# The four experts of layer 3 as one batch in place of two pairs

## The diff under test

All four experts form one batch: per normalisation one chain of inverse roots over 16 columns in place of two chains over 8. On TensorE the transposes of an expert are followed by the second product of the one before it; on ScalarE the Relu of an expert comes after the normalisation of the next. The product of the routing weights with the second bias moves ahead of the transposes, and the residual step on VectorE moves ahead of the second moments. The final sum over experts is as before.

```diff
-            PAIRS = ((0, 1), (2, 3))
+            ALL_E = (0, 1, 2, 3)
+            FEATURED = (0, 1)
...
-                    for pair in PAIRS:
-                        for e in pair:
-                            pe.wait_ge(un, NT * (e + 1))
-                            for t in range(NT):
-                                last = nc.tensor.transpose(bank[e][:, t * P:(t + 1) * P], hid_n[:, e, t, :], ident)
-                            last.then_inc(ut, 1)
-                        for e in pair:
-                            pe.wait_ge(h_done, e + 1)
-                            times(e, hT[e], w2, down)
-                        if pair[0] == 0:
-                            pe.wait_ge(wtd, 1)
-                            for t in range(NT):
-                                last = nc.tensor.matmul(bank[5][:, t * P:(t + 1) * P], weightsT[0:E4, t * P:(t + 1) * P], held["be2"], start=True, stop=True)
-                            last.then_inc(be_made, 1)
+                    pe.wait_ge(wtd, 1)
+                    for t in range(NT):
+                        last = nc.tensor.matmul(bank[5][:, t * P:(t + 1) * P], weightsT[0:E4, t * P:(t + 1) * P], held["be2"], start=True, stop=True)
+                    last.then_inc(be_made, 1)
+                    for e in ALL_E:
+                        pe.wait_ge(un, NT * (e + 1))
+                        for t in range(NT):
+                            last = nc.tensor.transpose(bank[e][:, t * P:(t + 1) * P], hid_n[:, e, t, :], ident)
+                        last.then_inc(ut, 1)
+                        if e >= 1:
+                            pe.wait_ge(h_done, e)
+                            times(e - 1, hT[e - 1], w2, down)
+                    pe.wait_ge(h_done, E4)
+                    times(E4 - 1, hT[E4 - 1], w2, down)
...
-                    for i, pair in enumerate(PAIRS):
-                        act.wait_ge(uscale, i + 1)
-                        for e in pair:
-                            normalise(e, hid_n, un)
-                        for e in pair:
-                            act.wait_ge(ut, e + 1)
-                            act.activation(hT[e], bank[e][:, :], ACT.Relu, bias=W("l3f", "be1")[:, e:e + 1],
-                                           scale=W("l3f", "g1")[:, e:e + 1]).then_inc(h_done, 1)
-                    for i, pair in enumerate(PAIRS):
-                        act.wait_ge(dscale, i + 1)
-                        for e in pair:
-                            normalise(e, out_n, dn)
+                    def relu(e):
+                        act.wait_ge(ut, e + 1)
+                        act.activation(hT[e], bank[e][:, :], ACT.Relu, bias=W("l3f", "be1")[:, e:e + 1],
+                                       scale=W("l3f", "g1")[:, e:e + 1]).then_inc(h_done, 1)
+                    act.wait_ge(uscale, 1)
+                    for e in ALL_E:
+                        normalise(e, hid_n, un)
+                        if e >= 1:
+                            relu(e - 1)
+                    relu(E4 - 1)
+                    act.wait_ge(dscale, 1)
+                    for e in ALL_E:
+                        normalise(e, out_n, dn)
...
-                    for pair in PAIRS:
-                        offsets(moments(pair, up, b1, hid_n, ubias, ustat, umean), uscale)
-                    for i, pair in enumerate(PAIRS):
-                        cut = moments(pair, down, b2, out_n, dbias, dstat, dmean)
-
-                        step(dve.tensor_tensor(v3(rstd[:, cut], 2), v3(rstd[:, cut], 2),
-                                               weights_of[:, :, pair[0]:pair[-1] + 1].rearrange("p t e -> p e t"), ALU.mult))
-                        offsets(cut, dscale)
-                        if i == 0:
-                            dve.wait_ge(be_made, 1)
-                            step(dve.scalar_tensor_tensor(out=r_tok[:, :, :], in0=x_tok[:, :, :], scalar=2.0, in1=v3(bank[5][:, :], NT),
-                                                          op0=ALU.mult, op1=ALU.add))
+                    offsets(moments(ALL_E, up, b1, hid_n, ubias, ustat, umean), uscale)
+                    dve.wait_ge(be_made, 1)
+                    step(dve.scalar_tensor_tensor(out=r_tok[:, :, :], in0=x_tok[:, :, :], scalar=2.0, in1=v3(bank[5][:, :], NT),
+                                                  op0=ALU.mult, op1=ALU.add))
+                    cut = moments(ALL_E, down, b2, out_n, dbias, dstat, dmean)
+                    step(dve.tensor_tensor(v3(rstd[:, cut], E4), v3(rstd[:, cut], E4),
+                                           weights_of[:, :, 0:E4].rearrange("p t e -> p e t"), ALU.mult))
+                    offsets(cut, dscale)
```

More of the change, by code:

```diff
@@ L2017, in normalise @@
                                            scale=rstd[:, k:k + 1]).then_inc(done, 1)
-                    for i, pair in enumerate(PAIRS):
-                        act.wait_ge(uscale, i + 1)
-                        for e in pair:
-                            normalise(e, hid_n, un)
-                        for e in pair:
-                            act.wait_ge(ut, e + 1)
-                            act.activation(hT[e], bank[e][:, :], ACT.Relu, bias=W("l3f", "be1")[:, e:e + 1],
-                                           scale=W("l3f", "g1")[:, e:e + 1]).then_inc(h_done, 1)
-                    for i, pair in enumerate(PAIRS):
-                        act.wait_ge(dscale, i + 1)
-                        for e in pair:
-                            normalise(e, out_n, dn)
+                    def relu(e):
[11 more added lines that the diff above has]
+                        normalise(e, out_n, dn)
                 @block.gpsimd
                 def _(pool):
-                    for e in PAIRS[0]:
+                    for e in FEATURED:
                         pool.wait_ge(dn, NT * (e + 1))
@@ L2070, in offsets @@
                                                  op0=ALU.mult, op1=ALU.mult).then_inc(done, 1)
-                    for pair in PAIRS:
-                        offsets(moments(pair, up, b1, hid_n, ubias, ustat, umean), uscale)
-                    for i, pair in enumerate(PAIRS):
-                        cut = moments(pair, down, b2, out_n, dbias, dstat, dmean)
-                        step(dve.tensor_tensor(v3(rstd[:, cut], 2), v3(rstd[:, cut], 2),
-                                               weights_of[:, :, pair[0]:pair[-1] + 1].rearrange("p t e -> p e t"), ALU.mult))
-                        offsets(cut, dscale)
-                        if i == 0:
-                            dve.wait_ge(be_made, 1)
-                            step(dve.scalar_tensor_tensor(out=r_tok[:, :, :], in0=x_tok[:, :, :], scalar=2.0, in1=v3(bank[5][:, :], NT),
-                                                          op0=ALU.mult, op1=ALU.add))
+                    offsets(moments(ALL_E, up, b1, hid_n, ubias, ustat, umean), uscale)
[6 more added lines that the diff above has]
+                    offsets(cut, dscale)
                     for e in range(E4):
-                        if e in PAIRS[0]:
+                        if e in FEATURED:
                             dve.wait_ge(featured, e + 1)
```

## The computation

```python
K_TOP = 2
xf = x.reshape(BN, D)                                  # D = 128
gate_scores = xf @ gate_W + gate_b                     # 4 experts
topk_scores, topk_idx = jax.lax.top_k(gate_scores, K_TOP)
weights = jax.nn.softmax(topk_scores, axis=-1)

def expert(w1, bb1, gg1, bbe1, w2, bb2, gg2, bbe2):    # w1, w2: 128 x 128
    h = jax.nn.relu(_layernorm(xf @ w1 + bb1, gg1, bbe1))
    return _layernorm(h @ w2 + bb2, gg2, bbe2)
all_out = jax.vmap(expert)(W1, b1, g1, be1, W2, b2, g2, be2)
exp_out = all_out[topk_idx, jnp.arange(BN)[:, None]]
out = jnp.sum(weights[..., None] * exp_out, axis=1)
return (out + xf).reshape(B, N, D)
```

## Baseline

| | us |
|---|---|
| median of 3 runs | 4661.58 (4660.66 to 4662.34) |
| profiled execution, its own time | 4660.41 |
| its span in the trace | 4658.4 |
| DVE busy, whole span | 2696.1 (58%) |
| PE busy | 3288.1 (71%) |
| ACT busy | 1867.5 (40%) |
| expert block, last group, first bias to last sum | 28.73 |
| last normalisation of all, start of first statistics to end of span | 4651.42 to 4658.4 |

### Profiler output for the unedited kernel

How to read it: one execution, slowest core, us unless ns; L and a number is a source line. 1 busy time by engine, 2 the same in 40 slices (tenths; PEclk the granted TensorE clock), 3 DMA queues, 4 the chain that set the end, 5 groups by cost and what they waited for, 6 DMA issues and landing times. The chain is left out here.

```text
span 4658.4 us, 67900 instructions
## 1 busy us (share of the span) xinstructions
PE 3288.1 (71%) x22126; PEld 2085.0 (45%) x22126; DVE 2696.1 (58%) x8522; ACT 1867.5 (40%) x5208; POOL 997.3 (21%) x1228
## 2 busy tenths in 40 slices
PE   5877888566776766677577677778676676668666
PEld 3444445334444534444344344444344454445444
DVE  4655556135564564555455655555576677666766
ACT  1544455123442432333233333323354556455645
POOL 1433334021341342233000000000020222022212
PEclk9887888778888988888787778778798788878888
DMA  2000000210000000000000000000000000000000
GB/s 87 3 2 5 2 2 2 92 48 4 1 4 3 1 4 3 3 2 4 35 1 0 0 0 0 0 0 0 0 1 3 3 0 3 3 3 0 3 3 2
DMA packets 21274, 38.36 MB, mean 8 GB/s; under 512 B 2172, under 2 KB 16541, under 8 KB 19928
## 3 DMA queue, kind: packets, MB, share of 16 engines
q1 hardware_dynamic: 18792, 31.82, 2.0%
q0 software_dynamic: 2304, 4.37, 0.4%
HBM read 27.86 MB, written 8.68 MB: 8 GB/s over the span
## 5 line engine op out<-in xcount | busy, mean ns | idle before, releaser
L669 POOL TENSOR_TENSOR prob<-prob,rsum 128x512 f32<-128x512 f32 x512 | 522.1, 1041 | 837.7 <-DVE rsum L606 837.7
L487 PE MATMUL banks<-bigB,bigA 64*128 64x256 f32 (+1 forms) x3072 | 421.6, 396 | 69.5 <-ACT prob L703 32.6
L523 PE MATMUL banks<-probT,bigC 128*64 128x256 f32 (+1 forms) x3072 | 393.7, 377 | 108.3 <-ACT probT L722 74.8
L593 DVE TENSOR_REDUCE nmax<-banks 128x4 f32<-128x1024 f32 x256 | 313.4, 1224 | 134.4 <-PE banks L487 134.4
L487 PEld LDWEIGHTS banks<-bigB,bigA 64*128 64x128 f32 x3072 | 260.8, 198 | 196.1 <-issue 73.9
L523 PEld LDWEIGHTS banks<-probT,bigC 128*64 128x64 f32 x3072 | 196.2, 137 | 294.9 <-ACT probT L722 205.1
L703 ACT ACTIVATE prob<-banks,nmax,tiny 128x256 f32<-128x256 f32 x512 | 284.4, 566 | 73.6 <-DVE nmax L600 73.0
L703 ACT ACTIVATE prob<-banks,nmax 128x256 f32<-128x256 f32 x512 | 238.4, 479 | 130.1 <-DVE nmax L593 130.1
L617 DVE COPY probT<-banks 128x512 f32<-128x512 f32 (+1 forms) x384 | 247.4, 644 | 37.5 <-PE banks L504 31.9
L722 ACT ACTIVATE probT<-banks 128x512 f32<-128x512 f32 (+1 forms) x384 | 213.8, 557 | 136.4 <-PE banks L504 135.7
L504 PEld LDWEIGHTS banks<-w_const,prob 64*128 64x128 f32 x5632 | 210.5, 141 | 123.0 <-issue 86.2
(11 more groups left out here) (367 smaller groups left out, 7038.6 us busy)
## 6 DMA issues: line engine op xcount, KB each, us to landing
home_l<-in_l1f SPq DMA_DIRECT2D x1, 2321.5 KB, 13.2
bigA<-in_l0f SPq DMA_DIRECT2D x4, 578.0 KB, 3.9
bigB<-in_l0f SPq DMA_DIRECT2D x4, 578.0 KB, 5.8
home_l<-in_l2f SPq DMA_DIRECT2D x1, 2312.0 KB, 10.2
home_l0a<-in_l3a SPq DMA_DIRECT2D x1, 2120.0 KB, 9.8
home_l0a<-in_l0a SPq DMA_DIRECT2D x1, 2048.0 KB, 10.6
slots<-prob SPq DMA_DIRECT2D x2, 1024.0 KB, 7.1
bigC<-rpe_rows SPq DMA_DIRECT2D x1, 2048.0 KB, 8.1
```

The source lines that it names most:

```text
L487: mm = nc.tensor.matmul(bank[2 * (i % 2) + e][:, qc * S:qc * S + keys[qc]], bigA[half(e), c, b * S + qc * P:b * S + qc * P + P], keys_of(c ...
L523: mm = nc.tensor.matmul(bank[6][half(e), q0:S], bigC[:, b * SC + kc, v_col(2 * c + e):v_col(2 * c + e) + HD], probT[:, i % 2, e, kc * S:kc ...
L593: reduced = dve.tensor_reduce(nmax[:, i, :, :], banks[:, 2 * (i % 2):2 * (i % 2) + 2, :] .rearrange("p e (q t) -> p e q t", q=SC), op=ALU. ...
L669: pool.tensor_tensor(v, v, rsum[:, i, e, :].unsqueeze(2).broadcast_to([P, SC, S]), ALU.mult)\
```

## Measured

Slower: a run takes 0.59% more time than it did.

The changed kernel takes 4687.8 us (median of 4 runs, 4686.62 to 4692.44) where the one before takes 4661.12 us (4659.56 to 4662.34): a ratio of 1.0059, 95% interval 1.0042 to 1.0077. It is slower by 27 us. The profiled execution took 4688.3 us, its span is 4686.5 us. Both kernels also have executions about 28 us shorter than these, for a reason in layer 2 that is told at the end; the numbers here compare the longer ones.

A forecast was written before the change was run, and what follows sets the result against it. VectorE was taken to set the pace in the expert block. Removed chains save 4.0 us per group, but lost overlap leaves each group 5.0 us longer; eight groups give 4661.6 + 40 = 4702 us, predicted as 4701, range 4684 to 4716.

The forecast's parts named there:

- The sum for the block: Expert block, last group's clock from 4622.09: the last expert's sum ends at about 4655.8 against 4650.82, 5.0 us lost per group.
- the first normalisation's offsets of all four experts: First normalisation: ready when ScalarE starts at 4631.4, 2.0 us sooner than the second pair's offsets before.
- the Relus finished: ScalarE, first half of block: 16 normalisations at 0.4 us and four Relus at 0.8, 9.6 us in all, to 4641.0.
- the last normalisations begun: ScalarE, second normalisation: starts at 4647.9, after 3.5 us of aggregation, chain, weights and offset; before, its final half started at 4646.12.
- VectorE's idle time ahead of the first product: VectorE, after the first chain and the 0.7 us residual product: idles about 5 us until the first product.
- that between products: VectorE, between the experts' products ahead of the second chain: idles 1.5 us.
- the tail from the last normalisations' start: End of block: 16 normalisations instead of 8, 6.4 us to 4654.3, then last multiplication and sum to about 4655.8.
- That a chain costs latency and not width: Inverse-root chains on VectorE: one with its offset takes about 2.0 us, taken as the same for 16 columns.
- The rival: Expert block: waits stay as they were, only the four microseconds of chains count, 4630 us; chance of faster 0.04.
- the group loses 5.0 us; eight groups lose 40 us: Whole kernel: the block's 5.0 us loss carried over eight groups, 4661.6 + 40 = 4702 us.

## Review

### Why the prediction was right in direction and block, and too high in the total

The forecast was 4701 us, in a range of 4684 to 4716; the measured median is 4687.8 us. The direction is right and the time lies in the range, near its low end. The loss is 27 us where 40 were forecast. That the time fell at the low end and not at the high one was not foreseen: with a block only 0.65 us longer, another order of the same work took 4710.3 us.

**The main cause of the slowdown is lost overlap, and it is shown.** With pairs, VectorE took the moments of one pair while ScalarE normalised the other, and waited 0.9 us for other engines in a group's expert block. As one batch it waits 9.8 us: 5.6 ahead of the second moments, as no product can be ready, 0.3 between products, and 3.9 behind the last chain, as all 16 normalisations come after it. All its idle time in the block grew by 8.1 us (from 2.8 to 10.9), and the two chains saved return 3.3 us of its work: the block grows by 4.8, from 28.73 to 33.50 us. Each half of the change carries its own wait: with the second normalisation alone back in pairs the 3.9 us are gone, the 5.6 stay, and the block takes 32.6 us; with the first back in pairs the 3.9 us stay, the 5.6 shrink to 1.4, and it takes 31.1 us.

**The sum for the block was right to 0.2 us, with terms that missed both ways.** It said 5.0 us more per group, to an end 33.7 us behind the first bias; measured were 4.77 us and 33.50. Its steps, counted from the first bias: the first normalisation's offsets of all four experts 2.0 us sooner than the second pair's before (1.97 measured), the Relus finished at 18.9 us (18.4), the last normalisations begun at 25.8 us (25.3). VectorE's idle time ahead of the first product was put at 5 us and was 5.62, that between products at 1.5 and was 0.3, together 0.6 too much; the tail from the last normalisations' start was put at 7.9 us and took 8.2. That these nearly cancel is luck.

**That a chain costs latency and not width was right.** From the variance to ScalarE's start it took 2.10 us over 16 columns and 2.01 over 8. The Trainium skill, in VectorE: DVE Perf Modes, section on the TRN2 errata, gives (N + 151) / 0.96 ns for a float32 tensor_tensor of N columns, as measured at 512 and 2048. It is an estimate from that formula that one takes 166 ns at 8 columns, 174 at 16 and 691 at 512; the traces agree, with 0.17 us at 8 columns, 0.17 to 0.18 at 16 and 0.69 at 512.

**The rival did not happen.** It held that the new order lets each product overlap the next normalisation, so that only the chains count, 4630 us. In the block the interleaving is worth something, but little: with the order of pairs put back and the batch kept, it takes 34.15 us instead of 33.50. The kernel as a whole then took 4710.3 us instead of 4687.8, since the stretch between the blocks also grew, in the profiled execution from its fifth group on.

**The step that failed is the last: "the group loses 5.0 us; eight groups lose 40 us".** It took the rest of a group as fixed. It is not: between the blocks, in unchanged code, the same work took 126.8 us instead of 128.3. TensorE's granted clock there was 0.88 on average instead of 0.85; where attention begins it was 0.89 instead of 0.68 over 16 us, in which TensorE got through 96 matmuls in place of 88. Seven such stretches gave back 10 of 38 us.

This refund could not have been had by a rule such as "a longer rest is paid back". The kernel before with 4.75 us of dummy work added behind each block, as long as the change's, had its clock fall to 0.83 and the rest of the group grow by 2.1 us: 4711.4 us. With the same work split, most of it ahead of the block's first moments, a group took the same 163.8 us. And 0.93 us added per group cost nothing at all, 157.0 us a group as before. In every profile the groups of layer 3 settled on average near one of three lengths (single ones lie up to 0.9 us off):

| kernel | block | between blocks | clock there | group |
|---|---|---|---|---|
| before | 28.7 | 128.3 | 0.85 | 157.0 |
| before, 0.93 us added | 28.7 to 28.9 | 128.2 (mean, with the 0.93) | 0.84 to 0.88 | 157.0 |
| changed, first normalisation in pairs | 31.1 | 129.4 | 0.83 | 160.4 |
| changed, second normalisation in pairs | 32.6 | 127.9 | 0.85 | 160.4 |
| changed (two profiles) | 33.5 | 126.9 | 0.87 to 0.88 | 160.4 |
| changed, products in order of pairs, early groups | 34.15 | 126.3 | 0.89 | 160.4 |
| the same, late groups | 34.15 | 129.7 | 0.83 | 163.8 |
| before, 4.75 us added behind | 28.7 | 135.1 (130.4 without the 4.75) | 0.83 | 163.8 |
| before, 4.75 us added, split | 28.6 | 135.2 (130.4 without the added) | 0.83 | 163.8 |

(us; "between blocks" is from the last sum to the next group's first bias.) That the clock makes the difference between the blocks is argued from this table and not shown by an experiment: with like code there the stretch is the longer the lower its granted clock is, from 126.3 us at 0.89 to 130.4 at 0.83. The Trainium skill, in TensorE: Matmul & The Clock Gate, section "What's actually happening", says that the array's clock is gated to one of two rates according to how busy TensorE has been; the traces agree so far as the records of each stretch show nothing but full and half rate, of which 0.85 and 0.88 are averages. Why a block of 33.5 us led to 160.4 us with the change and to 163.8 with dummy work was not found; no run set the clock itself.

### What to carry to other kernels

Count what a second chain lets the other engines do before merging it into the first: two chains of 2 us saved were worth less than the half batch of work that stood between them, because the engine that sets the pace had nothing else to do while one long batch went through the next engine. Price the change in its own stretch, and then read the granted clock of the unchanged stretches in both traces: in this loop, whose matmuls run at a varying clock, 0.93 us put into a group cost nothing, while a block 0.65 us longer cost nothing in some groups and 3.4 us in others. The stretch tells what a small edit did; the total adds what the rest of the loop made of it.

### What the runs showed of the hardware that was not expected

**The length of a loop's turn came in steps.** Groups of layer 3 took on average 157.0, 160.4 or 163.8 us in every kernel tried, 3.4 us apart, while the work put in differed by 0.9 to 5.4 us. One execution took 160.4 us for each of its first four groups and 163.8 to 164.1 from the fifth on, with nothing changed.

**One program has two levels, 28 us apart, by execution.** They come from layer 2, which no kernel here touches. The first and last start of one of its steps in eight groups, and the windows between them, in the first and in the second profile of the changed kernel:

```profile
L1770 DVEq FUSED_REGOPS  x8: 75/75/75, 2313.3 to 3269.2; - x8
2313.30:3269.20 955.90, 694.66 (x3402) 407.38 (x3402) 564.52 (x1743) 315.81 (x638) 37.76 (x28) 0.77 0.00 0
```

```profile
L1770 DVEq FUSED_REGOPS  x8: 75/75/75, 2314.0 to 3245.6; - x8
2314.00:3245.60 931.60, 669.66 (x3402) 398.46 (x3402) 563.21 (x1743) 315.76 (x637) 37.79 (x28) 0.81 0.00 0
```

A group of layer 2 takes 955.9 / 7 = 136.6 us in one, at a mean granted clock of 0.77, and 931.6 / 7 = 133.1 us in the other, at 0.81, for the same 3402 matmuls: again 3.4 to 3.5 us apart, which makes about 27 us in eight groups. What decides between them was not found. The totals follow: the kernel before at 4632 to 4637 and at 4657 to 4665 us, the changed one at 4662 and at 4683 to 4692 us. From level to level the change costs 27 to 28 us. A median over few runs can so be off by as much as the whole effect; in one set the kernel before had seven of thirteen runs on the short level, in a later set on the same chip one of thirteen.

**A short VectorE step waited out a GpSimd product.** With the second normalisation back in pairs, a step of 0.17 us took 0.91 us and ended as GpSimd's 1.09 us product over 128 x 512 elements did. In the kernel before, GpSimd's products ran beside VectorE's bias additions and statistics, and there no such delay is seen; the step itself met a product only in the product's last 0.15 us there, and took 0.18 us. What in the overlap matters was not tried.
